# Expert stage of a top-2 mixture of experts in units of 128 slots instead of tiles of 256

**Profiler page.** One profiled execution on the slowest core, in us unless ns is written; L12 is line 12 of the kernel. 1 busy time (PEld: TensorE's weight loads), 2 busy tenths in 40 slices (PEclk: granted clock), 3 DMA queues, 4 the chain that ended last, 5 costly groups with the idle time before them and its releaser, 6 DMA issues. The chain is left out here.

```text
span 1037.2 us, 26562 instructions
## 1 busy us (share of the span) xinstructions
PE 787.5 (76%) x8493; PEld 650.5 (63%) x8494; DVE 725.8 (70%) x1643; ACT 512.8 (49%) x798; POOL 411.8 (40%) x380
## 2 busy tenths in 40 slices
PE   1487756777777777745264999999999999999930
PEld 1254535655666666624233888888888888888820
DVE  5489968999999999977784545455455455455438
ACT  0577726876777777725493334334334343343300
POOL 0222206666566566643102334444444444344210
PEclk7599987998888888855596999999999999999975
DMA  9578853222222222103101111111111111111139
GB/s 301 185 250 291 290 194 86 65 63 61 61 56 61 58 55 60 41 2 113 50 0 31 37 42 52 46 45 47 51 43 42 51 44 41 51 49 37 16 119 368
DMA packets 114749, 92.12 MB, mean 89 GB/s; under 512 B 57933, under 2 KB 104015, under 8 KB 114704
## 3 DMA queue, kind: packets, MB, share of 16 engines
q1 hardware_dynamic: 107216, 72.91, 23.1%
q0 software_dynamic: 7488, 18.63, 5.8%
HBM read 61.87 MB, written 31.46 MB: 90 GB/s over the span
## 5 line engine op out<-in xcount | busy, mean ns | idle before, releaser
L1415 ACT ACTIVATE phase_region<-bank,zero,s_pre 128x512 f32<-128x512 f32 x156 | 121.4, 778 | 269.9 <-PE bank L1372 269.9
L1372 PE MATMUL bank<-phase_region,expert_weights 128*128 128x256 f16 x1872 | 213.6, 275 | 1.2 <-ACT phase_region L1409 1.2
L1386 PE MATMUL bank<-expert_weights,phase_region 128*128 x1872 | 213.9, 273 | 0.3 <-DVE phase_region L1438 0.3
L1372 PEld LDWEIGHTS bank<-phase_region,expert_weights 128*128 x1872 | 184.5, 99 | 24.0 <-issue 1.5
L1386 PEld LDWEIGHTS bank<-expert_weights,phase_region 128*128 128x128 f16 x1872 | 177.9, 98 | 27.4 <-issue 3.6
L1330 POOL DMA_INDIRECT expert_out<-beside_region,attn_weights x78 | 78.6, 1008 | 160.5 <-DVE beside_region L1426 128.6
L723 POOL TENSOR_TENSOR phase_region<-phase_region 128x1024 f16<-128x1024 f32 x64 | 136.7, 2136 | 7.8 <-ACT phase_region L843 7.8
L1436 DVE TENSOR_SCALAR phase_region<-phase_region,s_hid 128x512 f16<-128x512 f32 x156 | 86.8, 557 | 70.7 <-ACT phase_region L1415 70.4
L1426 DVE COPY beside_region<-bank 128x512 f32<-128x512 f32 x39 | 27.0, 692 | 143.4 <-PE bank L1386 143.4
L1438 DVE SCALAR_TENSOR_TENSOR phase_region<-phase_region,s_hid 128x512 f16<-128x512 f32 x156 | 117.3, 752 | 5.6
L885 PE MATMUL bank<-phase_region 128*128 128x128 f16 x512 | 84.4, 247 | 30.7 <-ACT beside_region L836 28.7
(11 more groups left out here) (188 smaller groups left out, 1196.3 us busy)
## 6 DMA issues: line engine op xcount, KB each, us to landing
expert_weights<-in_L_ffn_w_dram SPq DMA_DIRECT2D x16, 1024.0 KB, 6.5
qk_split<-beside_region SPq DMA_DIRECT2D x64, 128.0 KB
phase_region<-qk_split SPq DMA_DIRECT2D x64, 128.0 KB, 2.3
expert_weights<-expert_out SPq DMA_DIRECT2D x8, 1024.0 KB, 13.2
v_split<-beside_region SPq DMA_DIRECT2D x8, 544.0 KB, 4.7
beside_region<-v_split SPq DMA_DIRECT2D x64, 68.0 KB, 2.3
expert_weights<-in_ctx_dram SPq DMA_DIRECT2D x4, 1024.0 KB, 11.1
residual<-in_x_dram SPq DMA_DIRECT2D x4, 1024.0 KB, 11.8
```

Of the source, the lines that this page charges most:

```text
L1372: last = nc.tensor.matmul(psb[q][:, (f % 2) * SLOTS:(f % 2 + 1) * SLOTS], WS[:, bass.ds(e * (2 * EC * PIECE) + ((2 * c + a) * PIECE + f * ...
L1386: last = nc.tensor.matmul(psb[4 + tile.par][:, h * E:(h + 1) * E], hid[:, tile.par, s, f, h * P:(h + 1) * P], WS[:, bass.ds(e * (2 * EC * ...
L1415: nc.scalar.activation(gel[:, q % 2], psb[q][:, :], ACT.Gelu, bias=zero1[:, :], scale=s_pre[:, :])\
```

**Old kernel.**

| what | value |
| --- | --- |
| measured time, median of 3 (range) | 1040.85 us (1039.77 to 1043.74) |
| span of the profiled execution | 1037.2 us |
| time of the profiled execution itself | only its span is recorded; the three timed runs stand above |
| TensorE matmuls busy | 787.5 us, 76% of the span |
| VectorE, ScalarE, GpSimd busy | 725.8, 512.8, 411.8 us |
| mean granted TensorE clock | 0.879 |

**Computes.**

```python
# x: (32, 128, 256); first x = x + attention(layernorm(x), ctx), then the mixture of experts:
x = x + ffn(_layernorm(x), gate_w, w1, w2)        # 4096 tokens of 256, 8 experts, hidden 1024

def ffn(x, gate_w, w1, w2):
    probs = softmax(x @ gate_w)
    topw, topi = top_k(probs, 2)
    topw = topw / topw.sum(axis=-1, keepdims=True)
    # combine[token, expert]: the two weights, 0 for the other six experts
    for w1_i, w2_i, cw in experts:                # w1_i: 256 x 1024, w2_i: 1024 x 256
        h = gelu(x @ w1_i, approximate=False)
        out = out + cw[..., None] * (h @ w2_i)
```

**Change tried.** A unit of the expert stage is 128 slots; the lists are padded to multiples of 128, and the allowance is 71 units. A unit takes 4 transposes, 48 first-layer matmuls that stream 128 slots, and 24 second-layer matmuls that stream 256 columns as before. It has one gather and one scatter, two GELU pieces of 128x512, and one copy of 128x256 out of PSUM. There are four row buffers, four output buffers and eight index slots. The scatter of unit t-4 is issued after the gather of unit t. TensorE takes transposes of t, second layer of t-2, first layer of t; each of the two units in flight has two PSUM banks for the first layer and one for the transposes. The loop body holds 8 units, with 7 ahead of it and a drain behind.

```diff
--- before.py
+++ after.py
...
     T = B * S
     G4 = 4
     NG = B // G4
-    SLOTS = 256
+    SLOTS = 128
     NT = 2 * T // SLOTS + NX - 1
     TCOL = T // P
     LCOL = NX * TCOL
@@ -80,7 +80,7 @@
     PIECE = F
     NPIECE = 2 * NX * EC
     P_SHIFT = 12
-    assert NT % 3 == 0
+    assert NT * SLOTS >= 2 * T + NX * (SLOTS - 1) - (SLOTS - 1)
 
 
 
@@ -158,7 +158,7 @@
         wt_region = WT[:].rearrange("p s w c n -> p (s w c n)").bitcast(I32)
         listT = wt_region[:, 0:2 * (LCOL + 2)].rearrange("p (n a) -> p n a", a=2)
         iota_i = wt_region[:, 2 * (LCOL + 2):2 * (LCOL + 2) + LCOL]
-        gi = wt_region[:, 1024:1024 + 3 * 2 * SLOTS // P].rearrange("p (u n) -> p u n", u=3)
+        gi = wt_region[:, 1024:1024 + 8 * 2].rearrange("p (u n) -> p u n", u=8)
         tmap = sb("tile_map", [1, 2, NT + 1], I32)
         coef = sb("combine_coef", [P, B, 2], F32)
         psb = [pb(f"bank{i}") for i in range(8)]
@@ -1258,48 +1258,54 @@
 
 
         region_at[0] = 0
+        SQ = 512 // SLOTS
+        NQ = FC // SQ
+        XG, YB, GI = 4, 4, 8
         hid = carve(2 * 2 * FC * SLOTS, F16).rearrange("p (u s f n) -> p u s f n", u=2, s=2, f=FC)
         gel = carve(2 * 512, F32).rearrange("p (u n) -> p u n", u=2)
         xT = carve(2 * 4 * SLOTS, F16).rearrange("p (u a n) -> p u a n", u=2, a=4)
-        SH = SLOTS // P
         aux_at[0] = 0
-        xg = [beside(SH * 2 * E, F16).rearrange("p (h n) -> p h n", h=SH) for _ in range(3)]
-        ysb = [beside(SH * E, F32).rearrange("p (h n) -> p h n", h=SH) for _ in range(3)]
-        (g_idx, g0, g1, g2, t_T, t_cp, h_mm, gel_done, h_hi, h_split, y_mm, y_cp, sc0, sc1, sc2) = sems(
-            "g_idx", "g0", "g1", "g2", "t_T", "t_cp", "h_mm", "gel_done", "h_hi", "h_split", "y_mm", "y_cp",
-            "sc0", "sc1", "sc2")
-        gsem, ssem = [g0, g1, g2], [sc0, sc1, sc2]
+        xg = [beside(2 * E, F16) for _ in range(XG)]
+        ysb = [beside(E, F32) for _ in range(YB)]
+        (g_idx, g0, g1, g2, g3, t_T, t_cp, h_mm, gel_done, h_hi, h_split, y_mm, y_cp, sc0, sc1, sc2, sc3) = sems(
+            "g_idx", "g0", "g1", "g2", "g3", "t_T", "t_cp", "h_mm", "gel_done", "h_hi", "h_split", "y_mm", "y_cp",
+            "sc0", "sc1", "sc2", "sc3")
+        gsem, ssem = [g0, g1, g2, g3], [sc0, sc1, sc2, sc3]
         W2_AT = NX * EC * 2 * PIECE
         FH = PIECE // E
-        NQ = FC // 2
-
-        TP = 6
-        PEEL = 3
-        assert (NT - PEEL) % TP == 0
+
+        TP = 8
+        PEEL = 7
+        assert NQ == 2 and (NT - PEEL) % TP == 0 and TP % GI == 0 and TP % XG == 0
 
         class Tile:
 
             def __init__(self, i, o):
                 self.i, self.o = i, o
                 self.t = i * TP + o
-                self.par, self.buf = o % 2, o % 3
-                self.uses = i * (TP // 3) + o // 3
+                self.par, self.buf, self.slot = o % 2, o % XG, o % GI
+                self.uses = i * (TP // XG) + o // XG
 
             def next(self, d):
                 return Tile(self.i, self.o + d)
 
-        def tiles(eng, body):
+        def tiles(eng, body, drain=0):
 
             for o in range(PEEL):
                 body(Tile(0, o))
             with eng.Fori(0, (NT - PEEL) // TP) as i:
                 for o in range(PEEL, PEEL + TP):
                     body(Tile(i, o))
+            for o in range(NT, NT + drain):
+                body(Tile(0, o))
 
         def at_least(tile, n):
 
             return tile.o >= n
 
+        def real(tile):
+
+            return tile.o < NT
 
         with nc.Block() as block:
             @block.gpsimd
@@ -1308,54 +1314,49 @@
 
                     r = tile.buf
                     col = pool.value_load(tmap[0:1, 1, bass.ds(tile.t, 1)], min_val=0, max_val=LCOL)
-                    if at_least(tile, 3):
-                        pool.wait_ge(ssem[r], tile.uses * (16 * SH))
-                        pool.wait_ge(t_T, tile.t - 2)
-                    nc.gpsimd.tensor_copy(gi[:, r, :].rearrange("p (h a) -> p h a", a=2), listT[:, bass.ds(col, SH), :])\
+                    if at_least(tile, GI):
+                        pool.wait_ge(ssem[r], tile.uses * 16 - 16)
+                    if at_least(tile, XG):
+                        pool.wait_ge(t_T, tile.t - (XG - 1))
+                    nc.gpsimd.tensor_copy(gi[:, tile.slot, :], listT[:, bass.ds(col, 1), :].rearrange("p n a -> p (n a)"))\
                         .then_inc(g_idx, 1)
                     pool.wait_ge(g_idx, tile.t + 1)
                     pool.sem_inc(passed_pool, 1)
-                    for h in range(SH):
-                        nc.gpsimd.indirect_dma_start(
-                            out=xg[r][:, h, :], out_offset=None, in_=xs[:, :],
-                            in_offset=bass.IndirectOffsetOnAxis(ap=gi[:, r, 2 * h:2 * h + 1].bitcast(U32), axis=0))\
-                            .then_inc(gsem[r], 16)
+                    nc.gpsimd.indirect_dma_start(
+                        out=xg[r], out_offset=None, in_=xs[:, :],
+                        in_offset=bass.IndirectOffsetOnAxis(ap=gi[:, tile.slot, 0:1].bitcast(U32), axis=0))\
+                        .then_inc(gsem[r], 16)
 
                 def scatter(tile):
 
-                    r = tile.buf
                     pool.wait_ge(y_cp, tile.t + 1)
                     pool.sem_inc(passed_pool, 1)
-                    for h in range(SH):
-                        nc.gpsimd.indirect_dma_start(
-                            out=ys[:, :],
-                            out_offset=bass.IndirectOffsetOnAxis(ap=gi[:, r, 2 * h + 1:2 * h + 2].bitcast(U32), axis=0),
-                            in_=ysb[r][:, h, :], in_offset=None, bounds_check=2 * T - 1, oob_is_err=False)\
-                            .then_inc(ssem[r], 16)
+                    nc.gpsimd.indirect_dma_start(
+                        out=ys[:, :],
+                        out_offset=bass.IndirectOffsetOnAxis(ap=gi[:, tile.slot, 1:2].bitcast(U32), axis=0),
+                        in_=ysb[tile.buf], in_offset=None, bounds_check=2 * T - 1, oob_is_err=False)\
+                        .then_inc(ssem[tile.buf], 16)
 
                 def body(tile):
-                    fetch(tile)
-                    if at_least(tile, 2):
-                        scatter(tile.next(-2))
-
-                tiles(pool, body)
-                scatter(Tile(0, NT - 2))
-                scatter(Tile(0, NT - 1))
-                for r in range(3):
-                    pool.wait_ge(ssem[r], 16 * SH * (NT // 3))
+                    if real(tile):
+                        fetch(tile)
+                    if at_least(tile, XG):
+                        scatter(tile.next(-XG))
+
+                tiles(pool, body, drain=XG)
+                for r in range(XG):
+                    pool.wait_ge(ssem[r], 16 * len(range(r, NT, XG)))
 
             @block.tensor
             def _(pe):
                 def rows_T(tile):
 
-                    pe.wait_ge(gsem[tile.buf], tile.uses * (16 * SH) + 16 * SH)
-                    if at_least(tile, 1):
-                        pe.wait_ge(t_cp, tile.t)
-                    bank = psb[6][:, :].bitcast(F16).rearrange("p (a n) -> p a n", a=4)
-                    for h in range(SH):
-                        for a in range(4):
-                            last = nc.tensor.transpose(bank[:, a, h * P:(h + 1) * P],
-                                                       xg[tile.buf][:, h, a * P:(a + 1) * P], identh[:, :])
+                    pe.wait_ge(gsem[tile.buf], tile.uses * 16 + 16)
+                    if at_least(tile, 2):
+                        pe.wait_ge(t_cp, tile.t - 1)
+                    bank = psb[6 + tile.par][:, 0:2 * P].bitcast(F16).rearrange("p (a n) -> p a n", a=4)
+                    for a in range(4):
+                        last = nc.tensor.transpose(bank[:, a, :], xg[tile.buf][:, a * P:(a + 1) * P], identh[:, :])
                     last.then_inc(t_T, 1)
 
                 def expert(tile):
@@ -1364,12 +1365,12 @@
                 def hidden(tile, e):
                     pe.wait_ge(t_cp, tile.t + 1)
                     for q in range(NQ):
-                        if at_least(tile, 1):
-                            pe.wait_ge(gel_done, tile.t * NQ + (q + 1 - NQ))
-                        for f in (2 * q, 2 * q + 1):
+                        if at_least(tile, 2):
+                            pe.wait_ge(gel_done, tile.t * NQ + (q + 1 - 2 * NQ))
+                        for f in range(SQ * q, SQ * q + SQ):
                             terms = [(a, s, c) for a, s in ((0, 0), (0, 1), (1, 0)) for c in range(EC)]
                             for n, (a, s, c) in enumerate(terms):
-                                last = nc.tensor.matmul(psb[q][:, (f % 2) * SLOTS:(f % 2 + 1) * SLOTS],
+                                last = nc.tensor.matmul(psb[tile.par * NQ + q][:, (f % SQ) * SLOTS:(f % SQ + 1) * SLOTS],
```

(81 more changed lines are left out.)

**Forecast.** TensorE alone was taken to set the expert stage's pace (60.00 of 60 us busy). 39 tiles at 428 us become 71 units at 394, 34 us less, small costs about cancelling: 1008 us expected, between 1001 and 1042.

**Effect.** New time over old: 1.185, so slower.

The changed kernel takes 1232.92 us (median of 4 runs, 1232.57 to 1234.97) against 1041.09 us in the same comparison: a ratio of 1.185, 95% interval 1.182 to 1.188.

The account below looks back on a forecast made before the run.

Parts of the forecast that it names:

- A matmul that streams 128 columns costs half of one with 256, 0.056 us.: Expert stage on TensorE: a matmul streaming 128 columns with a new stationary block takes 0.056 us, against 0.110 us with 256.
- A unit takes 5.55 us, and 71 units 394 us.: Expert stage: 24 x 0.110 + 48 x 0.056 + 4 x 0.056 us a unit; 394 us against 428 for 39 tiles.
- The other engines should follow.: Expert stage, per unit: VectorE 3.0 us, GpSimd 2.4, ScalarE 2.1, half their work per tile; GpSimd with waits under 5.5 us.
- The way to the other side.: First layer: short matmuls with expert-dependent addresses take 0.068 us, costing 41 us more, kernel about 1047 us; slower given 0.16.
- The saving that was forecast: Expert stage: computed slots fall from 9984 to 9088, padding included, saving 34 us, all on the path; faster given 0.76.

**Why the prediction was wrong.**

**The main cause.** The sequencer of TensorE, which issues its instructions, and not its array, which multiplies, sets the pace of the new units. The weight blocks stand at addresses that depend on the expert, and the sequencer computes 48 of them per unit and fetches the expert's number twice. With constant addresses and no fetches, and every matmul, transfer and wait kept, the changed kernel takes 1000.7 us instead of 1232.9 (36 of these 232 us belong to the length of the loop, below). A unit then takes 5.53 us instead of 8.40, with TensorE busy throughout.

**A matmul that streams 128 columns costs half of one with 256, 0.056 us.** True of the array: with constant addresses the 48 of the first layer took 2.68 us. The step that failed was to carry that pace over to the changed kernel. I took it from transposes and from attention matmuls, and none of these has an address computation in the trace. In the first layer (48 matmuls with 128 columns each) 32 matmuls stand behind an address computation, and computations start about 0.13 us apart, though each shows as 46 ns. So 48 matmuls take 4.3 us, 0.090 us each. With 256 columns the array needed 0.110 us a matmul and the computations were hidden behind it. With 128 it needs 0.056, and they are not.

**A unit takes 5.55 us, and 71 units 394 us.** The array's part was right: 5.53 us a unit. The sum put the sequencer's work at nothing. With addresses computed and no fetches a unit took 6.73 us; with both it takes 8.40. A fetch shows as records of 302, 151 and 18 ns, but keeps the sequencer for 0.7 to 0.9 us, so two of them come to about the 1.67 us between these units. Halving the unit's slots halved the matmul time of the first layer, but not the number of its instructions or its 32 addresses: work that comes per tile was paid 71 times instead of 39.

**Costs that don't add.** Against constant addresses (1000.7 us), fetches alone cost 2.9 us (1003.5) and address computations alone 88 us (1089.0). Both together, in a loop of 4 units, cost 197 us (1197.3). While the array is the slower one, the sequencer gets ahead and a fetch passes unseen. Once the sequencer is the slower one, there is no lead, and every fetch stops the array: two holes of 0.52 and 0.38 us per unit stand in the timeline, and the first layer takes 4.31 us instead of the 3.88 that it took with computed addresses and no fetches. That these 0.43 us come from a start with nothing queued is argued, not shown. (In the run with computed addresses alone, the 7 units ahead of the loop had constant ones and took 38 us instead of 52, so its 88 us are too few and the step to 197 too large.)

**The loop.** I did not look at its length. TensorE's body of 8 units is fetched anew at each turn, and each of the seven turns stops the array for about 4 us, after which it runs for some microseconds at 1.2 GHz (granted 0.79 on average from 674 to 690 us, 1.00 in the same window of the run with the short loop). With TensorE's loop cut to 4 units the kernel took 1197.3 us, 35.6 less, and moved 0.41 MB of instructions instead of 1.49. By the Trainium skill, page "Runtime: NRT & Kernel Launch", section "Instruction fetch mechanics", a taken branch to a target outside the pages that are held forces a fetch of the target before execution goes on. The 4 us standstills and the 1.49 MB with 8 units in the body agree with that, and so does their absence with 4.

**"The other engines should follow."** Right. In the changed kernel with constant addresses VectorE is busy 31.5 us of 60, GpSimd 27.1 and ScalarE 22.3 (700 to 760 us), TensorE all 60.00.

**The way to the other side.** I named it: runs of 48 with addresses that hang on the expert might miss the pace. I gave it 0.068 us a matmul, from the transposes' weight loads, and 1047 us (41 us on top of 1008 would be 1049). It measured 0.090 us, and the fetches and loop turns came on top. The rows that price it were one query away, in the sequencer's records of the kernel before. There, too, the 32 computations of a first layer take 4.2 us (717.7 to 721.9), which the array's 5.24 us hide; an array that needs 48 x 0.056 = 2.7 us can't hide them. By these two numbers alone the first layer costs about 1.5 us more per unit, an estimate of some 107 us over 71 units, and the forecast gain turns into a loss before a fetch is counted.

**The saving that was forecast exists.** With the sequencer's work away, units of 128 take 1000.7 us, 40 us below the kernel before, where I had reckoned 34 us for the slots saved. Taking the same work away from the kernel before, in tiles of 256, gave only 0.5% (1037.0 against 1041.9 us); with that work gone from both, the smaller units are 36 us faster. So the smaller units do save array time; the sequencer more than takes it back.

The account of the 192 us: about 40 gained by the smaller units with constant addresses and no fetches; about 88 lost to address computations, about 108 to the fetches that the array no longer hides, and about 36 to the turns of the loop. (1000.7, 1089.0, 1197.3 and 1232.9 us are the steps.) Inside the loop the traces put 85 us to the computations, 95 to the fetches and 33 to the turns; another 14, in the 7 units ahead of it, belong to computations and fetches together. As the costs don't add, the split between these two holds for this order of steps alone.

**What to carry to other kernels.**

Before halving what a matmul streams, read the sequencer's records beside the array's: how many address computations, fetches of values and waits come per tile, and how far ahead of the array they finish. When matmuls get shorter but not fewer, as the first layer's did here, that lead is what is spent, and once it is gone even small fixed costs show at full price. A longer unrolled body can cost more per turn than it saves, so the instruction queue's megabytes belong in the comparison.

**What the runs showed of the hardware that was not expected.**

- An address computation shows as 46 ns but costs more: one starts about every 0.13 us in the first layer (32 in 4.2 us), in tiles of 256 slots and in units of 128 alike. With constant addresses the same matmuls ran at 0.056 us each. No run separates the computation from the issue of the matmuls that use its address.
- Two fetches of a value per unit cost next to nothing when the array is the slower one (2.9 us in 71 units) and 1.67 us a unit when the sequencer is, though their records add up to about 0.47 us each (302, 151 and 18 ns).
- A turn of a loop costs about 4 us of standstill on TensorE with 8 such units in the body and a gap of at most about 0.4 us with 4. The jump lies between these two sizes; where was not measured.
